# K/V units opened side by side by contraction quarter, and a row-mean column in the weights ahead of the last two norms

## The edit

It has two parts. In the opening the pieces arrive by contraction quarter (a quarter of ctx, the same quarter of the weights), three of the first eight through ScalarE's queue; the first four units run side by side in four PSUM banks, quarter by quarter, with the products of the high parts first. The stretches up to step 1's product take 28 quarters in place of 24, and "rest" 47 in place of 51. VectorE and ScalarE split the second half of ctx ahead of its quantising, and one weight half between its two batches.

Ahead of the last two norms, the weights of the last two head groups of step 4 and of step 5's output get a 257th column in each half, their row mean, made by ScalarE in the attention rounds. The projections with it give the mean of what is added. VectorE centres the rest of x while TensorE still projects; then one instruction subtracts the mean and adds, and the variance and the sum of x come after it. The unused matmuls ahead of each transpose go from 11 to 5, those at the start from 60 of 119 columns to 33 of 140. To make room, the last two item loads move into lastw ahead of the step 5 weights, and the weights of step 6 are loaded once all items are used.

```diff
-FILL = [("start", 4), ("start2", 4), ("start3", 4), ("quant", 4), ("quant2", 8), ... ("rest", 51), ("last", 4)]
-WARM = [("first", 60), ("norm4", 11), ... ("norm5", 11), ...]
+FILL = [("start", 4), ("start2", 4), ("start3", 6), ("quant", 4), ("quant2", 10), ... ("rest", 47), ("last", 4)]
+WARM = [("first", 33), ("norm4", 5), ... ("norm5", 5), ...]
...
-        PIECES = [(("c", 0), 0, 512)] + [(("w", 0), 512 * kc, 512) for kc in range(KC)]
-        PIECES += [(("c", 0), 512 * c, 512) for c in range(1, 4)]
-        PIECES += [(("c", 1), 512 * c, 512) for c in range(4)]
+        PIECES = [((name, 0), 512 * kc, 512) for kc in range(KC) for name in "cw"]
+        PIECES += [(("c", 1), 512 * kc, 512) for kc in range(KC)]
         PIECES += [(("w", p), SLOT // 2 * h, SLOT // 2) for p in (1, 2, 3) for h in range(2)]
-        ACT_SPLIT_AFTER = {2: (8, 9, 10, 11), 4: (12, 13), 13: (14, 15), 18: (16,), 21: (17,)}
-        DVE_SPLIT_AFTER = {6: (12, 13), 14: (14, 15), 18: (16,), 21: (17,)}
+        ACT_LOADS = (1, 3, 5)
+        ACT_SPLIT_AFTER = {4: (13,), 13: (14, 15), 18: (16,), 21: (17,)}
+        DVE_SPLIT_AFTER = {14: (14, 15), 18: (16,), 21: (17,)}
...
+        def quarter(n):
+            return (n % 4, n // 4) if n < 16 else (n // 4, n % 4)
+        def unit_bank(u):
+            return bank({2: 2, 3: 6, 4: 7}.get(u, u % 2))
+        def unit_before(u):
+            return {5: 1, 6: 0}.get(u, u - 2) if u > 4 else None
...
+            # SyncE, after kv_unit_done
+            for i in range(2):
+                sp.dma_start(last_w[i][:, :, 0:256], items_d[ITEMS - 2 + i].rearrange("p (a n) -> p a n", n=256))\
+                  .then_inc(s[f"last_in{i}"], 16)
...
+            sp.wait_ge(s["item_used"], ITEMS)
+            sp.dma_start(lw[:, o4:o4 + SLOT], l1w_d[4]).then_inc(s["l1w_in4"], 16)
...
+            def first_products():
+                whi, wlo = (v[:, 0:512] for v in hi_lo["w", 0])
+                chi, clo = (v[:, 0:512] for v in hi_lo["c", 0])
+                pe.wait_ge(s["high_done"], 2)
+                for c in range(4):
+                    pe.matmul(unit_bank(c), chi[:, P * c:P * c + P], whi, start=True, stop=False)
+                wait_low(pe, 0)
+                for c in range(4):
+                    pe.matmul(unit_bank(c), clo[:, P * c:P * c + P], whi, start=False, stop=False)
+                wait_low(pe, 1)
+                for c in range(4):
+                    pe.matmul(unit_bank(c), chi[:, P * c:P * c + P], wlo, start=False, stop=False)
...
-            warm("first", 7, kn[:, 0, 0:256].bitcast(BF16), 119)
-            fill("start")
+            warm("first", 7, kn[:, 0, 0:256].bitcast(BF16), 140)
+            first_products()
             fill("start2")
             fill("start3")
...
+            def out_last(i):
+                g = KVH - 2 + i
+                pe.wait_ge(s[f"last_in{i}"], 16)
+                pe.wait_ge(s["row_means"], i + 1)
+                pe.wait_ge(s["otx_ready"], 2 * g + 2)
+                for j in range(GH):
+                    for h in range(2):
+                        mm = pe.matmul(halves(1, 0, HALF)[h], otx[:, GH * g + j, :], last_w[i][:, 2 * j + h, :],
+                                       start=(i == 0 and j == 0), stop=(i == 1 and j == GH - 1), skip_group_check=True)
+                mm.then_inc(s["item_used"], 1)
...
-            project(4, of, l1w[3]).then_inc(s["ly_done"], 1)
+            pe.wait_ge(s["row_means"], 3)
+            for kc in range(KC):
+                for h in range(2):
+                    mm = pe.matmul(halves(4, 0, HALF)[h], of[:, kc, :], wo1[:, 2 * kc + h, :], start=(kc == 0),
+                                   stop=(kc == KC - 1), skip_group_check=True)
+            mm.then_inc(s["ly_done"], 1)
...
-            def centre(n):
-                link(dve.bn_stats(st_own, x2))
+            def row_stats(src):
+                link(dve.bn_stats(st_own, src))
                 dve.tensor_copy(st_other[0:T, :], st_own[T:P, :])
                 link(dve.tensor_copy(st_other[T:P, :], st_own[0:T, :]))
                 link(dve.bn_aggr(mv2, st12))
+            def centre_rest():
+                row_stats(x2)
+                link(dve.tensor_scalar(xn2, x2, mv2[:, 0:1], None, ALU.subtract))
+            def centre_with(n, k):
+                dve.scalar_tensor_tensor(xn2, ps[:, k, 0:256], ps[:, k, 256:257], xn2, ALU.subtract, ALU.add)\
+                   .then_inc(s["xn_ready"], 1)
+                dve.wait_ge(s["xn_ready"], n)
+                row_stats(xn2)
                 dve.tensor_scalar(ve2, mv2[:, 1:2], LN_EPS, None, ALU.add).then_inc(s["var_ready"], 1)
-                dve.tensor_scalar(xn2, x2, mv2[:, 0:1], None, ALU.subtract).then_inc(s["xn_ready"], 1)
+                dve.tensor_tensor(x2, ps[:, k, 0:256], x2, ALU.add).then_inc(s["x_summed"], 1)
                 dve.wait_ge(s["rstd_ready"], n + 1)
...
+            for i in range(8, 12):
+                split(i)
             for b in range(B):
-                split(8 + 2 * b)
-                split(9 + 2 * b)
...
+                split(12 + b)
...
-            dve.wait_ge(s["item_used"], ITEMS)
-            add_both(7)
-            centre(4)
+            dve.wait_ge(s["item_used"], ITEMS - 2)
+            add_both(7)
+            centre_rest()
+            dve.wait_ge(s["item_used"], ITEMS)
+            centre_with(4, 1)
...
+            centre_rest()
             dve.wait_ge(s["ly_done"], 1)
-            add_both(4)
-            centre(5)
+            centre_with(5, 4)
+            dve.wait_ge(s["x_summed"], 2)
...
+            # ScalarE: three of the first eight pieces are loaded from its own queue
+            for i in ACT_LOADS:
+                key, lo, n = PIECES[i]
+                act.dma_start(raw[key][:, lo:lo + n], kv_d[key[1] + 2 * (key[0] == "w")][:, lo:lo + n])\
+                   .then_inc(s[f"raw_in{i}"], 16)
...
-            evac("start")
-            evac("start2")
             act.wait_ge(s["scal_ready"], 1)
             affine(0)
+            for i in range(8, 12):
+                split(i)
             evac("start3")
...
             evac("quant")
+            split(12)
             affine(1)
...
+            def row_mean(src):
+                for j in range(4):
+                    act.activation(junk[j], src[:, 2 * j:2 * j + 2, 0:256], ACT.Copy, scale=1.0 / D,
+                                   accum_out=src[:, 2 * j, 256:257]).then_inc(s["mean_step"], 1)
+                means[0] += 4
+                act.wait_ge(s["mean_step"], means[0])
+                pair = src.rearrange("p (j h) n -> p h j n", h=2)
+                act.activation(pair[:, 1, :, 256], pair[:, 0, :, 256], ACT.Copy).then_inc(s["row_means"], 1)
+            means = [0]
             for u in range(NU + 2):
+                if u in (9, 13):
+                    act.wait_ge(s[f"last_in{u // 4 - 2}"], 16)
+                    row_mean(last_w[u // 4 - 2])
+                if u == NU + 1:
+                    act.wait_ge(s["l1w_in3"], 16)
+                    row_mean(wo1)
```

More of the change, by code:

```diff
@@ L47 @@
 FB_EB, FB_SB, FB_SB3, FB_N = 0, 2048, 2304, 2816
-L_AG, L_BT, L_ROWS, L_QKB, L_N = 0, 272, 784, 1296, 2064
+L_BT, L_ROWS, L_QKB, L_N = 0, 512, 1024, 1792
 SLOT = 2048
+HALF = 257
+WIDE = 8 * HALF
 SLOTS = 5
@@ L55 @@
 ITEMS = 34
-FILL = [("start", 4), ("start2", 4), ("start3", 4), ("quant", 4), ("quant2", 8), ("mix", 8), ("ln1", 1), ("heads", 3), ("soft1", 6), ("pv1", 3),
-        ("ln2", 9), ("ln2b", 1), ("route", 0), ("ffn1", 2), ("ffn2", 0), ("ffn3", 3), ("ffn4", 2), ("ln3", 5), ("ln3b", 1), ("q0", 5), ("rest", 51), ("last", 4)]
-WARM = [("first", 60), ("norm4", 11), ("turn4", 3), ("soft2", 9), ("pv2", 1), ("lo", 3), ("move", 2), ("norm5", 11), ("turn5", 3), ("rank", 2)]
+FILL = [("start", 4), ("start2", 4), ("start3", 6), ("quant", 4), ("quant2", 10), ("mix", 8), ("ln1", 1), ("heads", 3), ("soft1", 6), ("pv1", 3),
+        ("ln2", 9), ("ln2b", 1), ("route", 0), ("ffn1", 2), ("ffn2", 0), ("ffn3", 3), ("ffn4", 2), ("ln3", 5), ("ln3b", 1), ("q0", 5), ("rest", 47), ("last", 4)]
+WARM = [("first", 33), ("norm4", 5), ("turn4", 3), ("soft2", 9), ("pv2", 1), ("lo", 3), ("move", 2), ("norm5", 5), ("turn5", 3), ("rank", 2)]
 UNITS, TILES = 32, 8
@@ L77 @@
 raw_in8 raw_in9 raw_in10 raw_in11 raw_in12 raw_in13 raw_in14 raw_in15 raw_in16 raw_in17 mask_in
-x_up late_in l1w_in0 l1w_in1 l1w_in2 l1w_in3 l1w_in4 out_done
+x_up late_in ag_in last_in0 last_in1 row_means mean_step x_summed l1w_in0 l1w_in1 l1w_in2 l1w_in3 l1w_in4 out_done
 slot0 slot1 slot2 slot3 slot4 item_used high_done low_done
@@ L92, with build @@
 """.split()
-def build(nc, x_d, cst_d, fb_d, rw_d, ctx_d, kv_d, items_d, mask_d, late_d, l1w_d, out_d):
+def build(nc, x_d, cst_d, fb_d, rw_d, ctx_d, kv_d, items_d, mask_d, late_d, ag_d, l1w_d, out_d):
     with ExitStack() as ctx:
@@ L136, in build @@
         raw["w", 3] = vraw[:, SLOT:2 * SLOT]
-        PIECES = [(("c", 0), 0, 512)] + [(("w", 0), 512 * kc, 512) for kc in range(KC)]
```

(112 more changed lines are left out.)

## The program it belongs to

```python
def reference(x, ctx_4096, ...):            # x: 2 x 32 x 512, ctx: 2 x 512 x 512
    x = x + fake_quant(ln(x)) @ fake_quant(ctx)            # step 1, 8-bit grids
    x = x + attention_16_wide_heads(ln(x))                 # step 2
    x = x + experts(ln(x))                                 # step 3, 16 experts in 4 groups, and a shared one
    k, v = ctx @ Wk.T, ctx @ Wv.T                          # step 4: 8 K/V heads of 128, k is RMS-normed
    x = x + softmax(q(ln(x)) @ k.T / sqrt(128)) @ v @ Wo.T #   32 query heads
    x = x + (attention over the heads of a token)(ln(x)) @ Wo1.T + bo   # step 5
    h = ln(x)                                              # step 6
    x = x + h @ W.T + b + lora_of_the_best_rank(h @ A.T, h @ gate_w.T)
    return x
```

## Where the time went without the edit

| what | us |
|---|---|
| median of 3 runs | 246.63 (246.36 to 246.81) |
| the profiled execution's own time | 246.12 |
| its span in the trace | 243.9 |
| TensorE busy | 234.3 (96%) |
| VectorE busy | 110.0 (45%) |
| ScalarE busy | 107.3 (44%) |
| granted TensorE clock, mean | 0.998 |

### One profiled run, no edit

How to read it: one execution, slowest core, us unless ns; L and a number is a source line. 1 busy time by engine, 2 the same in 40 slices (tenths; PEclk the granted TensorE clock), 3 DMA queues, 4 the chain that set the end, 5 groups by cost and what they waited for, 6 DMA issues and landing times.

```text
span 243.9 us, 4459 instructions
## 1 busy us (share of the span) xinstructions
PE 234.3 (96%) x1759; PEld 158.0 (65%) x1764; DVE 110.0 (45%) x320; ACT 107.3 (44%) x293; POOL 30.0 (12%) x49
## 2 busy tenths in 40 slices
PE   7989989999999999999999999999999999999894
PEld 7568757678454566533788888875776776756451
DVE  2689654635473532433314420016644444027642
ACT  5578313736544230732698852225643424002100
POOL 1000000242201030333134320000000000010000
PEclk9999999999999999999999999999999999999999
DMA  6999948909799999889950001009969150000000
GB/s 207 326 404 420 417 189 301 382 9 379 227 383 360 424 426 420 367 309 424 429 226 0 0 4 43 3 0 336 427 273 300 46 175 0 3 0 1 5 3 22
DMA packets 9525, 52.86 MB, mean 217 GB/s; under 512 B 1248, under 2 KB 1504, under 8 KB 4000
## 3 DMA queue, kind: packets, MB, share of 16 engines
q1 hardware_dynamic: 9424, 52.51, 55.7%
q10 hardware_dynamic: 80, 0.07, 0.1%
HBM read 52.44 MB, written 0.13 MB: 215 GB/s over the span
## 4 chain that ended last, share of the span: by engine, by line
PE 85%; DVE 7%; DMA 3%; SPq 1%; issue 1%; ACT 1%; POOL 0%; ACTq 0%; POOLq 0%
PE ps L333 29%; PE ps L610 6%; PE ps L579 6%; PE ps L470 6%; PE ps L558 6%; PE ps L591 5%; PE ps L371 5%; PE ps L348 4%; PE ps L520 3%; PE ps L342 3%; PE ps L601 3%; DMA kT<-in_kv 3%; SPq L263 1%; DVE wsp L712 1%; PE ps L548 1%
## 5 line engine op out<-in xcount | busy, mean ns | idle before, releaser
L333 PE MATMUL ps<-wsp,cts 128*128 128x512 f32 x384 | 97.2, 401 | 1.5 <-DVE wsp L712 1.3
L333 PEld LDWEIGHTS ps<-wsp,cts 128*128 128x128 f32 x384 | 69.6, 188 | 19.6 <-issue 2.5
L932 DVE CUSTOM_DVE_ANT_0 r<-ps,kn 128x512 f32<-128x512 f32 x16 | 11.1, 691 | 29.2 <-PE ps L591 29.2
L1171 ACT ACTIVATE r<-r,sc 128x512 f32<-128x512 f32 x16 | 11.6, 724 | 21.5 <-DVE sc L932 21.5
L702 DVE TENSOR_SCALAR kn<-kn,sc 128x128 f32<-128x128 f32 x64 | 13.9, 280 | 14.6 <-POOL sc L1222 14.6
L1048 ACT ACTIVATE ksq<-kn 128x128 f32<-128x128 f32 x64 | 19.0, 298 | 0.5
L1053 ACT ACTIVATE V<-ps 128x512 f32<-128x512 f32 x16 | 9.5, 595 | 19.6 <-PE ps L333 19.5
L610 PE MATMUL ps<-r,V 128*128 128x128 f32 x128 | 17.0, 277 | 0.1
L1222 POOL TENSOR_TENSOR sc<-sc 128x4 f32<-128x4 f32 x16 | 16.6, 1039 | 1.3
L591 PE MATMUL ps<-kT,r 128*128 128x512 f32 x32 | 16.5, 602 | 0.0
L610 PEld LDWEIGHTS ps<-r,V 128*128 128x128 f32 x128 | 15.5, 192 | 0.5 <-ACT r L1180 0.5
(11 more groups left out here) (209 smaller groups left out, 279.9 us busy)
## 6 DMA issues: line engine op xcount, KB each, us to landing
ring<-in_items SPq DMA_DIRECT2D x34, 1024.0 KB, 8.9
lastw<-in_l1w SPq DMA_DIRECT2D x5, 1024.0 KB, 9.0
kT<-in_kv SPq DMA_DIRECT2D x12, 256.0 KB, 5.9
V<-in_ctx SPq DMA_DIRECT2D x2, 1024.0 KB, 9.7
kT<-in_kv SPq DMA_DIRECT2D x4, 512.0 KB, 10.0
r<-in_fb SPq DMA_DIRECT2D x1, 1408.0 KB, 5.7
lastw<-in_late SPq DMA_DIRECT2D x1, 1032.0 KB, 14.8
V<-in_kv SPq DMA_DIRECT2D x2, 512.0 KB, 9.8
```

Source lines behind the costliest of these rows:

```text
L333: mm = pe.matmul(bank(u % 2), a, w, start=(kc == 0 and q == 0), stop=(kc == KC - 1 and q == 2))
L1171: act.activation(pb[u % 3], pb[u % 3], ACT.Exp, bias=pmx[:, u:u + 1], scale=-1.0, accum_out=psm[:, u:u + 1]).then_inc(s["pexp_done"], 1)
```

## Measured

New time over old: 0.990, so faster.

| | before | after |
|---|---|---|
| median, us | 246.72 (246.36 to 247.14, 4 runs) | 243.93 (242.94 to 245.08, 4 runs) |
| ratio | | 0.990, 95% interval 0.9867 to 0.9932 |
| the profiled execution's own time, us | 246.12 | 244.66 |
| its span, us | 243.9 | 242.8 |
| TensorE busy, us | 234.3 | 231.8 |

The kernel is 2.8 us faster.

The account below looks back on a forecast made before the run. TensorE, busy for 96% of the span, was taken to bound both places; 2.0 us from the opening and 2.2 from the end gave 246.6 - 4.2 = 242.4 us, stated as 242.6, range 241.0 to 244.8.

Parts of the forecast that it names:

- the opening: K/V units up to step 1's product: earlier start, fewer stalls, smaller gap and moved quarters, less a later product; net 2.0 us less.
- the end: Last two norms: fewer unused matmuls on the chain and an earlier gate at the last norm; net 2.2 us less.
- The unused matmuls on the chain ahead of the fifth norm: Ahead of each norm ten unused matmuls take 2.32 us of the chain; six fewer save 1.3 us each.
- the gate: Last norm: it comes about 3.0 us behind the addition instead of 3.97, so only 0.9 us is gained there.
- ScalarE's row means: Attention rounds: about 3.5 us of ScalarE each, falling where ScalarE waits for the projections of two head groups.
- four more quarters: Opening: they run before step 1's product and leave "rest"; 12 matmuls, or 2.8 us.
- The start: Opening: it needs only two high parts, so the products begin earlier; 0.7 us gained.
- the stalls between the pieces: Opening, first 36 matmuls: each arriving pair of pieces frees four units' work at once; 1.2 us gained.
- the idle time ahead of the quantised x's transposes: Opening: gap of 1.25 us in which TensorE mostly waits for the quantised x, ready earlier; 1.0 us gained.
- step 1's product, forecast 0.8 us late: End of the opening: two more splits ahead of the quantised ctx let this product start about 0.8 us later.
- The rival: Opening: fewer unused matmuls leave TensorE at half clock over the first 36 matmuls, about 8 us more: 250.5 us; slower, 0.06.

Follow-up runs that it names:

- the second part alone: The kernel before with only the row-mean columns, earlier centring, 5 unused matmuls ahead of the last two transposes and the moved loads: 244.34 us, ratio 0.9926.

## Looking back

### Why the prediction was right in direction and too large in size

The prediction was 242.6 us, 2.0 us from the opening and 2.2 us from the end. The changed kernel took 243.93 us against 246.72, which lies inside the range of 241.0 to 244.8; the gain is 2.8 us, two thirds of the 4.2 us of the sum. That the range held owes something to chance: a loss that the sum didn't have fell within it.

**The main cause of the gain is the end.** With the row means, the earlier centring and the fewer unused matmuls alone, the kernel took 244.34 us against 246.31 for the kernel before, 2.0 us less where 2.2 were forecast. The terms were right. The unused matmuls on the chain ahead of the fifth norm went from 2.32 to 1.03 us, 1.3 us as forecast. At the last norm the gate moved from 3.97 to 2.96 us behind the addition; 3.0 was forecast. ScalarE's row means, 2.8 us each in the changed kernel's trace where some 3.5 were put, cost the attention rounds nothing: these are as long as before, 34.8 us.

**The main cause of the shortfall is a step that the prediction didn't have: work that is tied to unit numbers moved with the units.** It said that four more quarters (a unit of the K/V work) ahead of step 1's product would leave "rest", the last stretch of that filler, and gave 2.8 us for it. The quarters left (3.19 us with the unit's transposes). But two splits of the next weights on ScalarE, 1.99 us together, stand behind unit 13 by number; one unit more ahead of step 1 put them in front of the copy of the second norm's transposed x, and TensorE waited 1.55 us for that copy. A third split, 1.04 us behind unit 18, slid in the same way, and TensorE waited 0.74 us for a turned key unit. With these splits alone moved back by one unit the kernel took 241.59 us, ratio 0.980 (0.9751 to 0.9848) against 0.990 (0.9867 to 0.9932) for the change as made. Both waits were gone. Its gain over the kernel before, 246.31 us in the same rounds, is 4.7 us, no less than the 4.2 of the sum. With 60 unused matmuls at the start instead of 33 the same move of the splits took the kernel from 245.07 to 241.10 us. Against the second part alone (244.34 us, ratio 0.9926, 0.9899 to 0.9953) the opening with its splits moved back is worth 2.75 us; the two intervals are too wide to tell that from the 2.0 us forecast. The Trainium skill ("PSUM — Partial Sum Buffer", section "Engine vs sequencer instructions") says that ScalarE's queue is strictly first in, first out; the trace agrees, as the copy ran at 66.49 us, behind the splits, though its input was transposed from 64.00 us on.

**The start was not shown to be 0.7 us earlier.** TensorE's first product began at 6.00 us, against 5.86; in the four traces with the new opening it began at 5.71 to 6.00 us, in the two with the old one at 5.86 and 6.48. With eight pieces on two queues at once the first split started at 4.80 us, against 3.78 before. That term was wrong for the pair of traces that it was worked out from. The others of the opening were about right: the stalls between the pieces (1.2 us forecast) and the idle time ahead of the quantised x's transposes (1.0 us forecast) are gone, and step 1's product, forecast 0.8 us late, was 0.55 us late (25.89 against 25.34 us) in the trace of the kernel with the splits moved back, whose opening is the same program. One trace of each kernel does not settle tenths here: with the old opening and the new end, step 1's product started at 26.01 us.

**The rival came true in part.** It was that TensorE would do the first 36 matmuls at half clock, some 8 us more. In the changed kernel's own profile the first twelve products took about half pace (four in 2.08 us) and step 1's product started at 27.70 us, 1.8 us behind the trace of the kernel with the splits moved back, which has the same opening. The granted clock in the records is 1.00 there, so the records don't name a cause. The unused matmuls ahead of the products speak for the rival all the same, without proving it. In the kernel before they went at two paces, 31 in 3.04 us and, from 4.11 us on, 28 in 1.63 us; in the changed kernel's trace, with 140 columns in place of 119, the 33 stayed at the slower one to their end (25 in 3.10 us, then 8 in 1.14 us). With the splits moved back they did so too (the last 8 in 0.94 us), and yet the first four products took 1.21 us: what differs is how soon behind them the pace rises. With 33 unused matmuls the slow start appears in one trace out of two, with 60 and this opening in none of two. The rival's price was put at about 250.5 us, which counts the opening's 2.0 us as gained; with the 2.2 us of the end alone, as its words have it, it is 252.4 us. Putting back the 60 alone gave 245.07 us, no gain: in the profiled run, behind the wait of 1.55 us, the granted clock fell to 0.50 for over 3 us and the next projection took 5.28 instead of 3.63 us. How often the slow start comes, and how much of the spread of 2 us between runs of the changed kernel it makes, stays open: only one execution of it has a trace.

### What to carry to other kernels

When filler work is shifted by a unit, look for everything else that goes by the unit's number: on an engine that works in order, a split bound to "after unit 13" moves with it and can land in front of the one copy that the critical chain waits for, so the order of each engine's instructions around every such copy has to be compared, not only the amounts of filler. When a sum of gains falls short, set the start of the same instruction in both traces side by side along the kernel: the steps in the difference show the places, and one edit of those places decides whether they are the cause. A column of row means lets the centring of a residual run while the projection is still going, and its gain ends where the variance is first needed.

### What the runs showed of the hardware that was not expected

Behind a wait of TensorE of 1.55 us the granted clock dropped from 1.00 to 0.50 (2.4 to 1.2 GHz) until 69 us, in one trace out of two that have this wait, and the next projection took 1.65 us longer. In the other trace, where the wait came 1.8 us later (64.0 against 62.2 us for the transpose before it), the clock stayed at 1.00. What decides between the two stays open.

The records can show a granted clock of 1.00 on both sides of a change of pace: in the kernel before, the same unused matmul took 0.10 us (31 in 3.04 us) and then 0.06 us (28 in 1.63 us), all at 1.00.

With eight loads of 256 KB spread over two queues the first piece came later than with all eight on one (ScalarE's first split, which waits for it, at 4.50 to 4.80 us in four traces, against 3.78 and 3.86 in two), and the last ones earlier (VectorE's last split of the first eight at 10.39 against 11.45 us). The order of the pieces changed along with the queues, and no run separates the two.
